# A dot product over the channels moved from VectorE to ScalarE, in a fused attention and mixture-of-experts kernel

### Which function is being tuned?

```python
x = L0_attn_x                                  # (16, 256, 128), 4096 tokens of 128 channels
x = x + _layernorm(_L0_attn_ref(_layernorm(x, axis=-1), ...), axis=-1)
x = x + _layernorm(_L0_ffn_ref(_layernorm(x, axis=-1), ...), axis=-1)
return x

# the end of _L0_attn_ref: residual, layernorm, a tanh*cos bottleneck of 8 values, residual, layernorm
x1 = _layernorm(x + attn, g1, beta1)
qm = (x1 @ W1 + b1) @ Wm + bm
qe = jnp.tanh(qm) * jnp.cos(qm * (jnp.pi / 4))
ff = (qe @ Wqo + bqo) @ W2 + b2
out = _layernorm(x1 + ff, g2, beta2)

# _L0_ffn_ref: each token goes to the one expert of 8 with the largest router logit
router_probs = jax.nn.softmax(x_flat @ gate_w, axis=-1)
expert_idx = jnp.argmax(router_probs, axis=-1)
expert_w = jnp.take_along_axis(router_probs, expert_idx[:, None], axis=1)[:, 0]
for e in range(8):
    y = jax.nn.gelu(x_flat @ w1[e] + b1[e], approximate=False) @ w2[e] + b2[e]
    out = out + jnp.where(expert_idx == e, expert_w, 0.0)[:, None] * y
```

### What was edited?

The sum over channels of t times x moves from VectorE (one reduction for a group of four tiles) to ScalarE (four activations with an accumulated sum, one per tile), and takes the factor 1/C with it. The products now go to two buffers of their own instead of four, so `times_x(g)` waits, from g = 2 on, until `dot_x(g - 2)` has read its buffer. On ScalarE the four `dot_x` stand behind `square_t(3)` and ahead of `square_z(4)`; GpSimd's order is as it was. `dots` now stands behind `var_o(0)` and waits for all four sums. In `best`, the comparison reads the logits and not the difference, and one fused operation becomes two. `add_shift(0)` and `places(0)` move ahead of `weigh(5)` and `weight_in(0)`.

```diff
--- before.py
+++ after.py
@@ -129,6 +129,7 @@
 
         aT = [late(GT * P) for i in range(2)]
         ysq = [late(GT * P) for i in range(2)]
+        tx = [late(GT * P) for i in range(2)]
         qe9 = [late(TH * 32).rearrange("p (t n) -> p t n", t=TH) for i in range(NH)]
         qeT = [late(P) for i in range(2)]
         acc_s = late(GT * P)[0:64]
@@ -192,7 +193,6 @@
         xn = [gb[:, i, :, :] for i in range(2)]
         usq = [gb[:, 2 + i, :, :].rearrange("p t n -> p (t n)") for i in range(2)]
         zsq = gb[:, 0, :, :]
-        tx = [gb[:, 1 + i, :, :] for i in range(GH)]
         gw_sb = vecs[:, 0:NE]
         tri = sb("tri", [P, P])
         ones = sb("ones", [P, P])
@@ -311,7 +311,7 @@
         z_stored = sem("z_stored")
         step = {n: sem("c_" + n) for n in (
             "zero at_ps aT y_ps y xg ysq p1 acc acT va ra qe q8 tanh ang cos sa qe_ps qeT z_ps zsq t tsq "
-            "tx vb rb vc rc s1 x2c sqx vd rd xr ids").split()}
+            "tx dot vb rb vc rc s1 x2c sqx vd rd xr ids").split()}
         rsem = {n: sem("r_" + n) for n in "p e x i s".split()}
         scat = sem("scat")
         f_w = [sem(f"f_w{i}") for i in range(DEPTH)]
@@ -732,7 +732,9 @@
 
             def times_x(g):
                 pool.wait_ge(step["t"], 2 * g + 2)
-                nc.gpsimd.tensor_tensor(tx[g], t_of(g), x_all[:, g * GT:(g + 1) * GT, :], ALU.mult).then_inc(step["tx"], 1)
+                if g >= 2:
+                    pool.wait_ge(step["dot"], g - 1)
+                nc.gpsimd.tensor_tensor(tx[g % 2].rearrange("p (t c) -> p t c", t=GT), t_of(g), x_all[:, g * GT:(g + 1) * GT, :], ALU.mult).then_inc(step["tx"], 1)
 
             for g in range(GH - 1):
                 times_x(g)
@@ -965,9 +967,21 @@
                     sq = nc.scalar.activation(ysq[0][:, i * P:(i + 1) * P], u_sb[:, t, :], ACT.Square, scale=C ** -0.5, accum_out=tl[:, 9, t:t + 1])
                 sq.then_inc(step["tsq"], 1)
 
+            def dot_x(g):
+                act.wait_ge(step["tx"], g + 1)
+                if g:
+                    act.wait_ge(step["dot"], g)
+                for i in range(GT):
+                    t = g * GT + i
+                    dx = nc.scalar.activation(ysq[1][:, i * P:(i + 1) * P], tx[g % 2][:, i * P:(i + 1) * P], ACT.Identity, scale=1.0 / C,
+                                              accum_out=tl[:, 17, t:t + 1])
+                dx.then_inc(step["dot"], 1)
+
             def square_x(g):
                 act.wait_ge(step["x2c"], g + 1)
-                if g > GH:
+                if g == GH:
+                    act.wait_ge(step["dot"], GH)
+                else:
                     act.wait_ge(step["sqx"], g - GH)
                 for i in range(GT):
                     t = g * GT + i
@@ -1007,6 +1021,10 @@
             turn_qe(4)
             turn_qe(5)
             square_t(3)
+            dot_x(0)
+            dot_x(1)
+            dot_x(2)
+            dot_x(3)
             square_z(4)
             nc.scalar.activation(hT[:, 0:1], mhalf[:, 0:1], ACT.Exp)
             turn_qe(6)
@@ -1839,20 +1857,17 @@
                     x2 = nc.vector.scalar_tensor_tensor(srow[:, t, 0:C], u_sb[:, t, :], tl[:, 5, t:t + 1], x_all[:, t, :], ALU.mult, ALU.add)
                 x2.then_inc(step["x2c"], 1)
 
-            def dot_x(g):
-                dve.wait_ge(step["tx"], g + 1)
-                chain(nc.vector.tensor_reduce(tl[:, 17, g * GT:(g + 1) * GT], tx[g], AX_X, ALU.add))
-
             def dots():
+                dve.wait_ge(step["dot"], GH)
                 chain(nc.vector.tensor_tensor(T(18, 0), T(17, 0), T(3, 0), ALU.mult))
-                chain(nc.vector.tensor_tensor(T(18, 0), d2[:, 0:TH], T(18, 0), ALU.add))
+                chain(nc.vector.scalar_tensor_tensor(T(18, 0), d2[:, 0:TH], 1.0 / C, T(18, 0), ALU.mult, ALU.add))
                 chain(nc.vector.tensor_scalar(T(12, 0), T(4, 0), -LN_EPS, None, ALU.add))
                 chain(nc.vector.tensor_tensor(T(19, 0), std0[:, 0:TH], std0[:, 0:TH], ALU.mult))
 
             def var_by_parts():
                 dve.wait_ge(step["rc"], 1)
                 chain(nc.vector.tensor_tensor(T(12, 0), T(12, 0), T(5, 0), ALU.mult))
-                chain(nc.vector.scalar_tensor_tensor(T(12, 0), T(18, 0), 2.0 / C, T(12, 0), ALU.mult, ALU.add))
+                chain(nc.vector.scalar_tensor_tensor(T(12, 0), T(18, 0), 2.0, T(12, 0), ALU.mult, ALU.add))
                 chain(nc.vector.tensor_tensor(T(12, 0), T(12, 0), T(5, 0), ALU.mult))
                 nc.vector.tensor_tensor(T(6, 0), T(12, 0), T(19, 0), ALU.add).then_inc(step["vd"], 1)
 
@@ -1867,8 +1882,9 @@
                 over_e = lambda v: v.unsqueeze(2).to_broadcast([P, TH, NE])
                 over_t = lambda v: v.unsqueeze(1).to_broadcast([P, TH, NE])
                 chain(nc.vector.tensor_reduce(top, lo, AX_X, ALU.max))
-                chain(nc.vector.tensor_tensor(d, lo, over_e(top), ALU.subtract))
-                chain(nc.vector.scalar_tensor_tensor(pick, d, 0.0, over_t(pref[:, :]), ALU.is_equal, ALU.mult))
+                nc.vector.tensor_tensor(d, lo, over_e(top), ALU.subtract)
+                chain(nc.vector.tensor_tensor(pick, lo, over_e(top), ALU.is_equal))
+                chain(nc.vector.tensor_tensor(pick, pick, over_t(pref[:, :]), ALU.mult))
                 chain(nc.vector.tensor_reduce(first, pick, AX_X, ALU.max))
                 chain(nc.vector.tensor_tensor(pick, pick, over_e(first), ALU.is_equal))
                 nc.vector.tensor_tensor(rt[:, 0, h * TH:(h + 1) * TH, :], pick, over_t(side[:, :]), ALU.mult).then_inc(rsem["p"], 1)
@@ -1921,25 +1937,21 @@
             angle(1)
             fold(1)
             weigh(1)
-            dot_x(0)
             weigh(2)
             queries(1)
-            dot_x(1)
             var_z(0)
             weigh(3)
-            dot_x(2)
             var_o(0)
+            dots()
             gate_o(0)
             weigh(4)
-            dot_x(3)
-            dots()
             var_by_parts()
             logits(0)
             best(0)
+            add_shift(0)
+            places(0)
             weigh(5)
             weight_in(0)
-            places(0)
-            add_shift(0)
             add_x(0)
             weight_out(0)
             weigh(6)
```

### What does the profiler show before the change?

One profiled execution on the slowest core, in us unless ns is written; L12 is line 12 of the kernel. 1 busy time (PEld: TensorE's weight loads), 2 busy tenths in 40 slices (PEclk: granted clock), 3 DMA queues, 4 the chain that ended last, 5 costly groups with the idle time before them and its releaser, 6 DMA issues.

```text
span 555.4 us, 8496 instructions
## 1 busy us (share of the span) xinstructions
PE 377.2 (68%) x2408; PEld 256.2 (46%) x2408; DVE 412.6 (74%) x943; ACT 335.6 (60%) x666; POOL 262.4 (47%) x391
## 2 busy tenths in 40 slices
PE   0958437888877877877887879866000099999960
PEld 0744215555544444544544433465000088888850
DVE  4886728599999999999999953479885017676770
ACT  0334225299888988888889754575120167778740
POOL 8363013134444444444343110554877406777774
PEclk9999857588898899889889789978555589999995
DMA  9470202244455455554555099950011314667600
GB/s 209 28 162 9 57 6 59 58 107 126 120 130 134 111 136 128 130 135 128 142 116 131 27 152 151 156 154 1 29 40 54 92 40 132 204 194 204 176 18 0
DMA packets 81243, 58.16 MB, mean 105 GB/s; under 512 B 17619, under 2 KB 72919, under 8 KB 81196
## 3 DMA queue, kind: packets, MB, share of 16 engines
q1 hardware_dynamic: 75142, 53.12, 43.2%
q0 software_dynamic: 2496, 4.29, 2.3%
q10 hardware_dynamic: 3558, 0.20, 0.5%
HBM read 35.38 MB, written 23.11 MB: 105 GB/s over the span
## 4 chain that ended last, share of the span: by engine, by line
DVE 34%; PE 30%; issue 14%; POOL 9%; DMA 7%; ACT 3%; ACTq 1%; SPq 1%; POOLq 0%; DVEq 0%
DVE mxs L1606 9%; DVE big L1708 8%; PE ps L1446 7%; PE ps L1457 6%; DVE big L1680 6%; POOL sorted_rows L750 3%; DMA qk_parts<-proj 2%; PE ps L1271 2%; DMA arena<-m_parts 2%; PE ps L1284 2%; DVE gb L1520 2%; PE ps L1364 1%; DMA x_all<-sorted_rows 1%; PE ps L1369 1%; DMA bc2q_row<-in_L_attn_bc2q_dram 1%
## 5 line engine op out<-in xcount | busy, mean ns | idle before, releaser
L1680 DVE SCALAR_TENSOR_TENSOR big<-big,ps 128x1024 f32<-128x1024 f32 x64 | 74.5, 1214 | 14.5 <-ACT big L880 14.5
L1708 DVE SCALAR_TENSOR_TENSOR big<-big,ps 128x1024 f32<-128x1024 f32 x64 | 76.4, 1212 | 7.4 <-PE ps L1271 7.3
L1606 DVE TENSOR_REDUCE mxs<-ps 128x4 f32<-128x1024 f32 x64 | 76.4, 1215 | 2.2 <-PE ps L1143 2.2
L884 ACT ACTIVATE big<-big 128x1024 f32<-128x1024 f32 x64 | 66.3, 1053 | 9.1 <-DVE big L1708 8.7
L1258 PE MATMUL ps<-proj 128*128 128x256 f16 x256 | 45.9, 314 | 33.9 <-DVE mxs L1606 22.1
L880 ACT ACTIVATE big<-ps 128x1024 f32<-128x1024 f32 x64 | 63.7, 1015 | 2.7 <-PE ps L1258 2.1
L781 POOL DMA_INDIRECT out_dram<-arena,fidx x46 | 46.9, 1021 | 18.2 <-issue 17.9
L683 POOL CAST mtok<-mxs 128x8 bf16<-128x8 f32 x32 | 6.1, 189 | 104.0 <-DVE mxs L1606 104.0
L2021 DVE TENSOR_SCALAR arena<-ps,x_all 128x128 f32<-128x128 f32 x46 | 14.0, 347 | 54.0 <-PE ps L1466 44.0
L1271 PE MATMUL ps<-arena 98*128 98x256 bf16 x256 | 43.9, 301 | 7.8 <-DMA arena<-m_parts 4.8
L1258 PEld LDWEIGHTS ps<-proj 128*128 128x128 f16 x256 | 23.0, 108 | 52.3 <-DVE mxs L1606 29.9
(11 more groups left out here) (324 smaller groups left out, 870.4 us busy)
## 6 DMA issues: line engine op xcount, KB each, us to landing
big<-in_L_ffn_w_dram SPq DMA_DIRECT2D x46, 256.0 KB
qk_parts<-proj SPq DMA_DIRECT2D x16, 384.0 KB, 3.0
arena<-qk_parts SPq DMA_DIRECT2D x32, 192.0 KB, 3.4
sorted_rows<-zrow SPq DMA_DIRECT2D x16, 266.0 KB, 3.7
arena<-qk_parts SPq DMA_DIRECT2D x32, 128.0 KB, 4.0
proj<-u_parts SPq DMA_DIRECT2D x48, 64.0 KB
x_all<-sorted_rows SPq DMA_DIRECT2D x23, 133.0 KB
sorted_rows<-zrow SPq DMA_DIRECT2D x2, 1263.5 KB, 24.6
```

Of the source, the lines that this page charges most:

```text
L884: nc.scalar.activation(W[par1][:, n, :], W[par1][:, n, :], ACT.Exp).then_inc(p_ready, 1)
L1606: nc.vector.tensor_reduce(mxs[:, b1 % 2, :, 2 * n:2 * n + 2], src, AX_X, ALU.max, negate=True).then_inc(unit_free, 1)
L1680: nc.vector.scalar_tensor_tensor(W[par][:, n, :], W[par][:, n, :], 10.0, f, ALU.add, ALU.mult).then_inc(unit_free, 1)
L1708: nc.vector.scalar_tensor_tensor(W[par][:, n, :], W[par][:, n, :], 0.05, slot_of("log", b, n), ALU.mult, ALU.add).then_inc(unit_free, 1)
```

### What were the times without the change?

| what | us |
|---|---|
| time, median of 3 runs | 556.99 (556.63 to 557.13) |
| the profiled execution, its time | 557.13 |
| its span | 555.4 |
| VectorE busy in 377 to 387 | 9.38 of 10.00 |
| VectorE busy in 387 to 413 | 22.98 of 26.00 |
| GpSimd busy in 387 to 413 | 21.56 of 26.00 |
| ScalarE, the four squares of group 3 in `square_t` (L965) | 369.63 to 370.90 |
| VectorE, the last operation of `best(0)` (L1874) | from 380.13, 0.29 long |
| VectorE, the reciprocal that ends `weight_out(0)` (L1909) | from 386.14, 0.26 long |
| GpSimd, its first scatter (L750) | from 387.46 |
| GpSimd, its last scatter (L750) | from 437.2 |
| GpSimd, idle ahead of the root of half 1 at 390.40 | 0.17 |

### What happened to the run time?

The edit cost 1.1% of the run time.

The changed kernel takes 562.91 us against 556.63 us for the kernel before (medians of 15 executions each): ratio 1.0109, 95% interval 1.0085 to 1.0133. It is slower by about 6.1 us (1.09% of 556.6), and the interval is 4.7 to 7.4 us. The ratio leaves out one execution of the changed kernel, of 566.86 us, which was in a slower state; so it is not quite the quotient of the two medians.

A forecast was written before the change was run, and what follows sets the result against it. The prediction took VectorE, almost always busy up to 413, and GpSimd, nearly back to back from its first scatter, to set the stage's end. It summed 557.0 + 4.6 + 0.4 = 562.0 us, range 559.8 to 563.6.

The forecast's parts named there:

- the four reductions: VectorE: four reductions of 0.67 us leave it, 2.7 us, but all of that saving is gone in its waits.
- The chain from the root to the first scatter: GpSimd, half 0: the root waits behind times_x(2) for dot_x(0), 4.6 us late, and the first scatter is 4.6 us late too.
- the work from there to the end of `weight_out(0)`: VectorE, from var_by_parts to weight_out(0): the work stays about the same, so the first scatter is 4.6 us late.
- Behind the first scatter: GpSimd, roots of half 1: later squares and a longer best(1), less a part for slack, add 0.4 us.
- The later squares: ScalarE: square_z(6) and square_z(7) come later, as exps(0) stands behind places; some 0.5 us more for half 1's roots.
- the longer `best` of half 1: VectorE, best(1): its added operation costs 0.3 us behind the first scatter.
- GpSimd's slack of 0.5 us: GpSimd, idle ahead of a root of half 1: 0.5 us of slack takes a part of the added delay.
- the other outcome: GpSimd doesn't end up waiting for dot_x(0), the root keeps its place: 2.7 us less 0.6 come off, 555.0 us; faster 0.07.

### Why was the prediction right, and where a term was too small?

The prediction was 562.0 us, in a range of 559.8 to 563.6 us; the measured time is 562.91 us, against 556.63 us before. The forecast loss was 5.0 us and the measured one about 6.1 us.

**The main cause.** More than half of the loss, 3.06 of the stage's 5.61 us, comes from GpSimd's list. The third product of t and x, which now has only two buffers to go to, waits for ScalarE to have summed the first one; and behind that product, in the same list, stands the first root of half 0 (the power that GpSimd takes of the variances of the first four groups), which needs none of this and which the whole path to the scatters waits for. Counted from the first product, the root starts at 13.42 us and not at 8.97, 4.45 us late, and the first scatter is 4.60 us late. Three runs show it. With four product buffers in the changed kernel the stage from the first product to the last scatter is 79.89 us, against 82.95 us with the change and 77.34 us before. With two buffers but the root ahead of the third product it is 79.80 us. And the kernel before with nothing but such a wait added, for ScalarE's squares of group 3, loses 3.29 us (stage 80.63 us; 559.27 us, ratio 1.0054, interval 1.0026 to 1.0082).

**How the 5.6 us of the stage divide.** By differences of these runs:

| part of the change | us | from |
|---|---|---|
| the third product's wait, with the root behind it | 3.06 | 82.95 - 79.89 |
| the sums on ScalarE and the later place of `dots`, less the work taken from VectorE | 1.60 | 79.89 - 78.29 |
| the order of `places` and `weight_in`, and the longer `best` | 0.95 | 78.29 - 77.34 |

Each length is of one profiled execution. The middle row is a difference of two runs and not a run of its own. In the run with four buffers VectorE idles 2.78 us in front of `dots`, for ScalarE's last sum: that is where the reductions taken from VectorE went in that run. `var_by_parts` starts 18.59 us after the first product there, and 17.02 us in the run with the order and `best` alone, so 1.57 of the 1.60 us have arisen by then. The parts are taken off in this order. The root's delay of 4.45 us is more than its 3.06 us because, with the root in time, ScalarE's sums become the later of the two waits.

**That the four reductions would be no gain: right.** The prediction said that the 2.7 us which VectorE saves are lost in waits there. VectorE waits 5.25 us for the root and 0.59 us for the last sum, where before it waited 0.66 us for the root. The Trainium skill, "Perfetto Trace Analysis", section "Optimizing Scalar/DVE Operations", says that where VectorE is saturated, moving work to ScalarE may make sense. VectorE was busy 9.38 of 10.00 us in 377 to 387, so the advice seems to fit; here it did not pay: the work taken away had stood ahead of 377, where VectorE waited for other engines at several places, and the new wait of GpSimd held up its list for longer than the reductions had. Even without that wait (four product buffers) the moved sums cost 1.60 us instead of gaining anything.

**The chain from the root to the first scatter: right, the last number in part by luck.** The root was to be 4.6 us late and was 4.45; `var_by_parts` 4.5 and was 4.26; the first scatter 4.6 and was 4.60. The last one fits so well because two small errors cancel: `var_by_parts` was 0.24 us less late than forecast, and the work from there to the end of `weight_out(0)`, which was said to stay about the same, grew by 0.34 us (from 9.25 to 9.59 us). In that stretch stand the operation more of `best` and, in `places`, a wait of 0.17 us for TensorE that the kernel before hadn't.

**Behind the first scatter: the term was too small.** The prediction took 0.5 us for the later squares and 0.3 us for the longer `best` of half 1, and then let GpSimd's slack of 0.5 us take a part, which left 0.4 us. Measured, it is 5.61 - 4.60 = 1.01 us. The later squares made 0.70 us: the first root of half 1 came that much later than the shift of the first scatter (5.30 against 4.60), as `weigh(7)` waited 0.52 us for them. From that root to the third, with the longer `best` between them, it is 0.21 us more (5.51 against 5.30), and 0.10 us comes behind. The failed step is the slack, which took off nothing. The third root of half 1 waits for VectorE in both kernels: it starts 0.1 us after the end of VectorE's last operation of `var_x(1)`.

```profile
409.67 0.17 DVE L1862 SCALAR_TENSOR_TENSOR late_s<-late_s 128x16 f32<-128x16 f32 x1
```

```profile
411.99 0.17 DVE L1877 SCALAR_TENSOR_TENSOR late_s<-late_s 128x16 f32<-128x16 f32 x1
```

The first of these rows is of the kernel before, where the root starts at 409.94, and the second of the changed kernel, where it starts at 412.25. VectorE had been pushed by the same 0.7 us and then by its longer `best`, so this operation comes 0.92 us later against the first scatter (23.13 us behind it and not 22.21), and the idle time in front of the root did not shrink but grew, from 0.53 us to 0.77 us. With the order and `best` alone changed, the stretch behind the first scatter grew by 0.88 us (50.63 against 49.75).

**The price of the other outcome.** The prediction gave 555.0 us for the case in which the root keeps its place. Its own terms, 557.0 less 2.7 and plus 0.6, make 554.9 us. With the root in its place (four product buffers) the kernel took 558.86 us, ratio 1.005, so no gain came even then: the saving of VectorE went into its wait for ScalarE's last sum.

**What stays open.** The ratio says 6.1 us (4.7 to 7.4), the stage 5.6 us; the stage lies within the interval. The first product started between 356.7 and 357.4 us in four of the profiles and at 359.9 us in two (that of before, and of the order and `best` alone); what makes an execution one or the other stays open.

### What carries over to other kernels?

When an operation gets a new wait, look at what stands behind it in the same engine's list: here a product that nobody was in a hurry for held a root that everything waited for, and the root's delay, 4.45 us, was more than the 2.7 us of work that was moved. Halving the buffers between two engines is such a new wait, and its price is read from when the reader will really be done (370.90 us for the squares ahead of it), not from how short the read is; the one operation that matters, moved ahead of the waiting one, takes more than half of the loss away (3.15 of 5.61 us here), with no work or memory more. Slack on one engine is worth something only if the engine that it waits for isn't pushed by the same delay.

### What did the runs show of the hardware?

- Operations of VectorE with two inputs in SBUF stood still while GpSimd multiplied. `var_o`'s first operation behind the root, 128x16 elements from SBUF twice, took 1.15 us in the changed kernel: it started at 373.09 and ended at 374.24, beside GpSimd's product from 372.95 to 374.21. It took 0.18 us in the run with the root ahead of the third product, where no product ran at that time:

```profile
368.57 0.18 DVE L1827 TENSOR_TENSOR late_s<-late_s 128x16 f32<-128x16 f32 x1 [0.37 <-POOL late_s L722]
```

  A reduction with one input was not slowed: 0.68 us in the kernel before, from 363.47, with a product from 363.63, and 0.67 us from 367.88, where GpSimd was idle. The roots did not stop VectorE either: in the kernel before an operation with two inputs took 0.18 us at 370.22, in the middle of the root that ran from 368.84 for 2.90 us:

```profile
363.47 0.68 DVE L1844 TENSOR_REDUCE late_s<-gb 128x4 f32<-128x512 f32 x1
...
370.22 0.18 DVE L1804 TENSOR_TENSOR late_s<-late_s 128x16 f32<-128x16 f32 x1
```

  The Trainium skill, "GPSIMD Engine Reference", section "1. Specifications", names this contention for VectorE instructions with two SBUF inputs. These traces agree beside the products; beside the roots they show none of it (0.18 us).
- A wait of ScalarE for the end of its own work just before costs about 0.2 us each time. Activations of one `dot_x` start 0.29 us apart, and across the border of two groups, where `dot_x` waits for the one before, 0.51 us apart (368.62 to 369.13, the changed kernel with four product buffers). The first `dot_x`, which waits for no work of ScalarE, follows the square ahead of it by 0.30 us (367.44 to 367.74):

```profile
368.32 0.34 ACT L974 ACTIVATE arena<-gb 128x128 f32<-128x128 f32 x1
368.62 0.33 ACT L974 ACTIVATE arena<-gb 128x128 f32<-128x128 f32 x1
369.13 0.31 ACT L974 ACTIVATE arena<-gb 128x128 f32<-128x128 f32 x1
```

  Three such borders (0.51, 0.48 and 0.48 us) make 0.6 us together beyond the 0.29, part of why VectorE found the last sum late in that run.
